# Results of the last two row groups in halves of 256 columns, and one reciprocal moved up

## The diff under test

Groups 2 and 3 get their result in two instructions of 256 columns each, and each half is stored by a DMA of its own as soon as it is ready: 128 rows of 1 KB, where a whole group is 128 rows of 2 KB. There are six stores where there were four. The reciprocal of group 2 is issued ahead of `row_above(3)`, and the wait for it stands ahead of the first half of the result; the reciprocal of group 3 stays behind the result of group 2.

```diff
-                sp.wait_ge(shared["stored"], 16 * G)
+                sp.wait_ge(shared["stored"], 16 * (2 * G - ABOVE_BY_ACT))
...
         def store(g):
-            sp.wait_ge(res_ready[g], 1)
-            sp.dma_start(out[g * P:(g + 1) * P, :], res[:, g, :]).then_inc(stored, 16)
+            if g < ABOVE_BY_ACT:
+                sp.wait_ge(res_ready[g], 1)
+                sp.dma_start(out[g * P:(g + 1) * P, :], res[:, g, :]).then_inc(stored, 16)
+            else:
+                for half in (0, 1):
+                    at = slice(half * (F // 2), (half + 1) * (F // 2))
+                    sp.wait_ge(res_ready[g], half + 1)
+                    sp.dma_start(out[g * P:(g + 1) * P, at], res[:, g, at]).then_inc(stored, 16)
...
-        def row_result(g):
+        def row_scale(g):
+            dve.wait_ge(o_sd_ready, g + 1)
+            return mark(dve.reciprocal(o_st[:, g, 2:3], o_st[:, g, 0:1]))
+
+        def row_result(g, scaled=0):
             if g < ABOVE_BY_ACT:
                 dve.wait_ge(early_h1_ready, g + 1)
                 dve.tensor_tensor(res[:, g, :], h1[:, g, :], x1[:, g, :], ALU.add).then_inc(res_ready[g], 1)
             else:
                 dve.wait_ge(h1_ready, g - ABOVE_BY_ACT + 1)
-                dve.wait_ge(o_sd_ready, g + 1)
-                step(dve.reciprocal(o_st[:, g, 2:3], o_st[:, g, 0:1]))
-                dve.scalar_tensor_tensor(out=res[:, g, :], in0=h1[:, g, :], scalar=o_st[:, g, 2:3], in1=x1[:, g, :],
-                                         op0=ALU.mult, op1=ALU.add).then_inc(res_ready[g], 1)
+                dve.wait_ge(dve_step, scaled)
+                for half in (0, 1):
+                    at = slice(half * (F // 2), (half + 1) * (F // 2))
+                    dve.scalar_tensor_tensor(out=res[:, g, at], in0=h1[:, g, at], scalar=o_st[:, g, 2:3],
+                                             in1=x1[:, g, at], op0=ALU.mult, op1=ALU.add).then_inc(res_ready[g], 1)
...
         row_aggregate(3)
+        scaled = row_scale(2)
         row_above(3)
-        row_result(2)
-        row_result(3)
+        row_result(2, scaled)
+        scaled = row_scale(3)
+        row_result(3, scaled)
```

## What the kernel has to compute

```python
def _layernorm(x, axis=-1, eps=1e-05):
    m = jnp.mean(x, axis=axis, keepdims=True)
    v = jnp.var(x, axis=axis, keepdims=True)
    return (x - m) / jnp.sqrt(v + eps)
...
    h = jnp.maximum(_layernorm(x, axis=-1), 0.0)
    x = x + _L0_gnn_ref(h, adj, ...)      # quantised matmuls: relu(h @ W), then adj @ that
    h = jnp.maximum(_layernorm(x, axis=-1), 0.0)
    x = x + _L1_gnn_ref(h, adj, ...)      # attention over the pairs, times h
    return x
```

## Where the time went without the edit

| | us |
|---|---|
| time, median of 2 runs | 64.38 (64.19 to 64.58) |
| time of the profiled execution | 64.83 |
| span of its slowest core (core 3) | 63.1 |
| spans of the eight cores | 60.5 to 63.1 |
| VectorE busy in the span | 47.9 (76%) |
| TensorE matmuls busy in the span | 46.7 (74%) |
| share of DMA in the chain that ended last | 20% |

### Its profile

The page is one execution under the profiler, slowest core; times in us unless marked ns, Lnnn a source line. Parts: engine busy times, 40 slices in busy tenths (PEclk is TensorE's granted clock), DMA queues, the critical chain, the costliest instruction groups (busy, mean ns, idle before and its releaser), DMA issues.

```text
span 63.1 us, 1083 instructions; the slowest of 8 cores (60.5 to 63.1 us)
## 1 busy us (share of the span) xinstructions
PE 46.7 (74%) x294; PEld 27.4 (43%) x294; DVE 47.9 (76%) x132; ACT 38.4 (61%) x84; POOL 26.3 (42%) x53
## 2 busy tenths in 40 slices
PE   0300891099999999999999999999999999930000
PEld 0300650076798787753853544544464343400000
DVE  1840007988979999549959999999899999799900
ACT  1800894399504969759930899699699865903000
POOL 5877800000045688867007689801950000491000
PEclk9999999999999999999999999999999999999855
DMA  0899969999999991278710872820000000004470
GB/s 0 192 404 303 231 184 325 356 361 294 353 285 322 344 333 52 35 255 238 183 47 0 214 230 70 236 74 27 0 0 0 0 0 0 0 16 182 161 307 31
DMA packets 2523, 10.48 MB, mean 166 GB/s; under 512 B 441, under 2 KB 441, under 8 KB 2130
## 3 DMA queue, kind: packets, MB, share of 16 engines
q1 hardware_dynamic: 1872, 7.87, 38.2%
q0 software_dynamic: 640, 2.51, 14.2%
q10 hardware_dynamic: 2, 0.00, 0.0%
HBM read 9.96 MB, written 1.05 MB: 175 GB/s over the span
## 4 chain that ended last, share of the span: by engine, by line
PE 35%; DVE 31%; DMA 20%; issue 7%; ACT 1%; SPq 1%; DVEq 0%
PE psum L318 16%; DMA scan<-adj_scan 14%; DMA late_in<-nodes,index 6%; DVE x_bn L647 6%; PE psum L339 6%; PE psum L380 5%; PE psum L358 4%; DVE hi_max L684 3%; DVE o_bn L796 3%; DVE heaviest L689 3%; DVE x L791 2%; PE psum L328 2%; DVE lo L669 2%; DVE support L664 2%; DVE x_lin L658 2%
## 5 line engine op out<-in xcount | busy, mean ns | idle before, releaser
L318 PE MATMUL psum<-ones,ident 128*128 128x256 f16 x64 | 14.1, 403 | 3.7 <-DMA scan<-adj_scan 3.7
L318 PEld LDWEIGHTS psum<-ones,ident 128*128 128x128 f16 x64 | 8.6, 140 | 7.3 <-DMA scan<-adj_scan 3.8
L339 PE MATMUL psum<-wq,xqT 128*128 128x512 f16 x48 | 11.7, 379 | 0.0
L689 DVE TENSOR_REDUCE heaviest<-scan 128x10 f32<-128x1280 uint32 (+3 forms) x4 | 5.8, 1482 | 5.9 <-DMA scan<-adj_scan 5.9
L358 PE MATMUL psum<-support,lo 128*128 128x512 f16 x32 | 10.0, 379 | 0.3
L358 PE MATMUL psum<-support,hi 128*128 128x512 f16 x32 | 9.9, 380 | 0.0
L520 ACT ACTIVATE sr<-psum,sc 128x512 uint16<-128x512 f32 x12 | 8.1, 686 | 2.1 <-PE psum L339 1.4
L948 POOL DMA_INDIRECT late_in<-nodes,index x6 | 7.1, 1178 | 4.9 <-DVE index L749 3.7
L936 POOL TENSOR_SCALAR zq<-x_in,x_lin 128x512 uint8<-128x512 f32 x4 | 3.0, 770 | 11.6 <-DVE x_lin L658 11.6
L512 ACT ACTIVATE xqT<-psum,byte_top 128x1024 f16<-128x1024 f16 x6 | 6.6, 1109 | 0.9 <-PE psum L328 0.9
L526 ACT ACTIVATE scan_sink<-scan 128x128 bf16<-128x128 uint32 x16 | 4.7, 295 | 3.9 <-DMA scan<-adj_scan 3.9
(11 more groups left out here) (107 smaller groups left out, 79.4 us busy)
## 6 DMA issues: line engine op xcount, KB each, us to landing
scan<-adj_scan SPq DMA_DIRECT2D x2, 1024.0 KB, 10.7
scan<-adj_scan SPq DMA_DIRECT2D x2, 768.0 KB, 13.2
w_sb<-weight SPq DMA_DIRECT2D x2, 512.0 KB, 10.7
x_in<-own_x SPq DMA_DIRECT2D x2, 512.0 KB, 12.7
adj_in<-own_adj SPq DMA_DIRECT2D x1, 1024.0 KB, 20.5
out<-res SPq DMA_DIRECT2D x4, 256.0 KB, 2.6
late_in<-nodes,index POOLq DMA_INDIRECT x8, 4.7
par_row<-scalars ACTq DMA_DIRECT2D x1, 0.0 KB
```

The source lines that it names most:

```text
L318: pe.matmul(keep_ps, ident[:, :], ones[:, :].bitcast(F16), start=True, stop=True)
L339: mm = pe.matmul(psum[:, I_BANK + i % 2, :], xqT[:, p % 2, i % 2 * FT + c, :], wq[:, c, :], start=(c == 0), stop=(c == FT - 1))
L689: return mark(dve.tensor_reduce(heaviest[:, tiles], scan_words[:, tiles, :], AX.X, ALU.max))
```

## Measured

The edit cost 2.5% of the run time.

| | before | changed |
|---|---|---|
| time, median of 2 runs, us | 64.38 (64.19 to 64.58) | 65.98 (65.90 to 66.07) |
| time of the profiled execution, us | 64.83 | 66.07 |
| span of the slowest core, us | 63.1 (core 3) | 64.3 (core 2) |
| spans of the eight cores, us | 60.5 to 63.1 | 61.1 to 64.3 |

The ratio is 1.0253, with an interval of 1.0189 to 1.0316: slower by 1.6 us, where 0.25 us faster was forecast, and outside the range. The interval begins just under 2%, so whether the loss is over 2% is open.

A forecast was written before the change was run, and what follows sets the result against it. The prediction took one serial tail, VectorE's work after the last TensorE sum and then the last store, to bound the kernel. It summed +0.15 us on VectorE and -0.4 us on the store to -0.25 us: 64.13 us, range 63.7 to 64.6.

The forecast's parts named there:

- The step that failed: Last group's stores on SyncE: first half issued about 0.4 us ahead of the second, covering the 0.34 us of an issue.
- The sum: Tail after the last TensorE sum: +0.15 us on VectorE and -0.4 us on the last store, together -0.25 us.
- VectorE's cost: VectorE's tail: two added instructions cost +0.25 us, an earlier reciprocal saves about 0.1; last result 0.15 us later.
- The smaller last store: Queue at the end: last store falls from 256 to 128 KB, its transfer 0.35 to 0.45 us less, taken as 0.4.
- the one named: Last stores: if 1 KB packets take nearly as long as 2 KB, no transfer is saved and the time is 64.6 us.
- The range: Whole kernel: 63.7 to 64.6 us around 64.13; chances 0.03 faster, 0.95 within 2%, 0.02 slower.

## Looking back

### Why the prediction was wrong

**The main cause.** Storing the last two row groups in halves puts SyncE at work on four issues just when the core fetches instructions. The fetch is one packet of 8 KB on the instruction queue. In four profiles of the changed kernel it began 1.1 to 1.8 us after ScalarE branched to the end block and lasted 0.4 to 2.0 us. On 28 of the 32 cores the issue of a half was not done until the fetch was: it ended 0.11 to 0.14 us after the packet, and the longest took 2.1 us instead of 0.34. From VectorE's last result to the end of the last issue it took 1.05 to 1.34 us on the mean of eight cores, and 0.36 before. With ScalarE's branch held back until the last result, and nothing else changed, that stretch was 0.45 us on all of 16 cores, and the time fell from 65.07 to 64.14 us, while the kernel before took 64.65 on the same chip (ratios to it 1.0059, 1.0005 to 1.0113, without the hold and 0.9897, 0.9809 to 0.9985, with it). With only the stores in halves, and VectorE's results whole, the loss was there as well: 65.79 us against 64.94, ratio 1.013 (1.0068 to 1.0191).

**The step that failed.** The forecast counted 0.34 us for an issue and let the first half's issue hide in the 0.4 us until the second was ready. The 0.34 us was the median of the four issues before, but 0.59 us, its maximum, stood in the same line. It was the second store's issue, which took 0.52 to 1.29 us on the eight cores and ended 0.37 to 0.39 us behind a 16 KB instruction packet on each of them, so an issue held by a fetch was there to be seen before the change. The forecast also looked at the stores only as data on a queue, and left out the instruction queues, which the page of the profile lists beside it (`q14 instruction`, 6 packets). From the last result to the end of the last issue the cores took 1.08 us on the mean instead of 0.36. The sum had -0.25 us; with these 0.72 us it comes to +0.47 us, and the tail, from the start of the last `row_sum` to the last landing, grew by 0.42 us on the mean of eight cores (7.01 to 7.42 us). Of the 0.72 us about 0.09 us is no fetch: with ScalarE's branch held the stretch is still 0.45 us, as an issue right behind another took 0.41 to 0.43 us.

**VectorE's cost was right.** Two more instructions, less a part of one reciprocal, were to make the last result 0.15 us later; measured 0.13 us (4.20 to 4.33 us from the last `row_sum` to the last result). With that part alone, and each group stored whole, the kernel took 64.89 us against 64.57, with a ratio of 0.9987 (0.9929 to 1.0046).

**The smaller last store was right.** A last store of 128 KB instead of 256 was to land 0.4 us sooner; from the end of the last issue to the landing the mean fell from 2.45 to 2.02 us. With ScalarE's branch held in both kernels, so that its fetch begins only after the last issue is done, it is 1.97 us whole and 1.45 us halved.

**The loss came another way than the one named.** The forecast named one way to a loss: that packets of 1 KB take nearly as long as packets of 2 KB. Their medians are 45 and 84 ns, so it was not that.

**The fetch was there before.** The one behind ScalarE's branch did not stretch the issue of the third or fourth store then: the third was issued before it, and the fourth, issued during it, took 0.33 to 0.36 us. But on five of eight cores the last completion of the stores came 0.5 to 1.1 us behind the last but two. Holding ScalarE's branch brought the landing from 2.45 to 2.01 and 1.94 us after the last issue, and took the kernel before from 64.65 to 64.11 us, ratio 0.994 (0.9891 to 0.9989).

**The size.** The first comparison said 1.6 us, with two executions on either side. In that pair of traces the slowest core's span grew by 1.24 us: 0.71 us lies ahead of the last `row_sum`, 0.13 us on VectorE, 0.30 us in the issues and 0.10 us in the landing. The part upstream did not come back: with twelve executions the changed kernel's median was 0.4 us higher on two chips (65.37 against 64.94, and 65.07 against 64.65), with ratios of 1.0004 (0.9939 to 1.0069), which tells no loss apart, and 1.0059 (1.0005 to 1.0113). The latest core begins the tail anywhere from 54.8 to 56.8 us over eleven profiles, with the change or without, and the kernel before alone took 63.68 to 66.16 us in 19 executions on one chip. So the repeatable loss, mostly the stretched issues, is 0.35 to 0.6 us in the tail and by the medians about 0.4 us in the time; with ScalarE held in both kernels it is gone from the medians (64.14 and 64.11 us). The other microsecond or so of the first result is put down to that spread by elimination, since no run made it come and go. The range, 0.9 us wide, took no account of it, and should have: the spans of the eight cores before were 60.5 to 63.1 us.

**The branch and its fetch.** The Trainium skill, "Runtime: NRT & Kernel Launch", section "Instruction fetch mechanics", says that a taken branch to a page that is not at hand forces a DMA fetch of it, before execution can go on. The trace agrees that a branch is followed by a fetch, and moving ScalarE's branch moved it. It does not show ScalarE waiting: on a core of the changed kernel whose issue took 2.0 us its next instruction began 0.50 us after the branch, 0.64 us ahead of the packet. The one held up was SyncE. The Trainium skill's "DMA: Bandwidth & Descriptors", section "Queues, rings and completion order", says that a DMA engine takes turns between the queues a whole packet at a time. The completions that came 0.5 to 1.1 us late on five of eight cores of the kernel before agree with it. Why the issue itself waits on SyncE, and how much would have to be outstanding for that, no run here shows.

### What to carry to other kernels

Before a store at the end is cut into pieces, look at what else uses the DMA engines in that window, the rows of the instruction queues as well, and at the maximum of the issue's duration, not its median alone. An engine that has finished early can still cost time: its branch to the end brings a fetch, and holding that branch until the last result was worth 0.5 us to the kernel before (64.65 to 64.11 us) and 0.9 us to the changed one (65.07 to 64.14 us). Where eight cores reach the tail with a spread of over 2 us (53.4 to 55.8 us in the kernel before), two executions on either side don't measure a change of half a microsecond.

### What the hardware did that I had not expected

- A DMA issue on SyncE took up to 2.1 us instead of 0.34. In one of 2.0 us hardly a byte moved for about 1 us, and it was done 0.11 us after an 8 KB instruction packet.
- Not every issue in such a packet is held: in the kernel before the fourth store's took 0.33 to 0.36 us, wholly inside the packet on six of eight cores, while the second store's ended 0.37 to 0.39 us behind a 16 KB packet on all eight.
- Packets of 8 KB on the instruction queue took from 0.3 us to 1.9 us in the tails of the two traces; the one behind ScalarE's branch, in the midst of the stores, never less than 0.5 us.
- A branch of one engine was felt by another. Four engines reach their last branch in turn here, and in the kernel before one fetch begins 1.1 to 1.3 us behind ScalarE's on each of the eight cores.
